# Second turn of a fused two-block kernel: weight rests in pieces, VectorE waits for the row factors, one division moved

**Trace summary.** How to read it: one execution, slowest core, us unless ns; L and a number is a source line. 1 busy time by engine, 2 the same in 40 slices (tenths; PEclk the granted TensorE clock), 3 DMA queues, 4 the chain that set the end, 5 groups by cost and what they waited for, 6 DMA issues and landing times.

```text
span 727.6 us, 13039 instructions
## 1 busy us (share of the span) xinstructions
PE 697.1 (96%) x4548; PEld 595.7 (82%) x4548; DVE 527.1 (72%) x983; ACT 371.8 (51%) x710; POOL 360.4 (50%) x362
## 2 busy tenths in 40 slices
PE   7998798999999999999999999999999999998996
PEld 7887686888878888888878888898878888787885
DVE  3877986776877677785877678784877678798432
ACT  6665526743475536753366545754366535624231
POOL 3014614654539265554548265463638355385354
PEclk9999999999999999999999999999999999999999
DMA  7810000201211011110112011110022010011121
GB/s 231 249 30 1 1 30 1 74 30 30 73 31 60 28 31 61 68 34 29 39 62 59 14 43 58 59 43 15 28 59 86 14 43 29 30 45 44 59 67 50
DMA packets 31875, 37.04 MB, mean 51 GB/s; under 512 B 2958, under 2 KB 23140, under 8 KB 31844
## 3 DMA queue, kind: packets, MB, share of 16 engines
q1 hardware_dynamic: 31844, 36.63, 15.9%
HBM read 32.30 MB, written 4.33 MB: 50 GB/s over the span
## 4 chain that ended last, share of the span: by engine, by line
PE 70%; DVE 7%; POOL 4%; issue 3%; ACT 1%; DMA 1%; POOLq 0%; DVEq 0%; ACTq 0%
PE gate_ps L506 18%; PE sums L506 17%; PE up_ps L506 16%; PE transit L506 9%; PE transit L498 3%; POOL hid_l L1214 2%; POOL act_sb L1223 2%; PE transit L595 2%; PE transit L615 2%; PE transit L639 1%; DVE wk L1505 1%; DVE act_sb L1470 1%; DVE act_sb L1472 1%; PE transit L626 1%; PE transit L529 1%
## 5 line engine op out<-in xcount | busy, mean ns | idle before, releaser
L1214 POOL TENSOR_TENSOR hid_l<-act_sb,hid_h 128x512 fp32r<-128x512 f32 x120 | 161.9, 1349 | 180.8 <-ACT hid_h L996 180.7
L1470 DVE SCALAR_TENSOR_TENSOR act_sb<-act_sb,gate_ps 128x512 f32<-128x512 f32 (+1 forms) x128 | 86.7, 678 | 115.1 <-ACT act_sb L978 115.0
L996 ACT ACTIVATE hid_h<-act_sb 128x512 fp32r<-128x512 f32 (+1 forms) x128 | 80.4, 628 | 99.5 <-POOL act_sb L1223 80.8
L1223 POOL TENSOR_TENSOR act_sb<-act_sb,late 128x512 f32<-128x512 f32 x64 | 94.9, 1483 | 56.4 <-DVE act_sb L1472 53.4
L506 PE MATMUL sums<-down_h,hid_h 128*128 128x256 f32 x320 | 91.7, 286 | 3.2 <-POOL hid_l L1214 3.2
L506 PE MATMUL sums<-down_h,hid_l 128*128 128x256 f32 x320 | 90.6, 283 | 0.0
L506 PE MATMUL sums<-down_l,hid_h 128*128 128x256 f32 x320 | 90.6, 283 | 0.0
L1472 DVE TENSOR_TENSOR act_sb<-act_sb,up_ps 128x512 f32<-128x512 f32 x120 | 82.4, 687 | 4.1
L978 ACT ACTIVATE act_sb<-gate_ps 128x512 f32<-128x512 f32 x80 | 47.2, 590 | 72.4 <-PE up_ps L506 61.2
L506 PEld LDWEIGHTS sums<-down_h,hid_h 128*128 128x128 f32 x320 | 60.8, 190 | 7.7 <-issue 4.9
L506 PEld LDWEIGHTS sums<-down_l,hid_h 128*128 128x128 f32 x320 | 61.0, 191 | 2.0
(11 more groups left out here) (209 smaller groups left out, 1716.5 us busy)
## 6 DMA issues: line engine op xcount, KB each, us to landing
late<-combine_rows SPq DMA_DIRECT2D x64, 256.0 KB, 3.1
ctx_tok<-in_ctx SPq DMA_DIRECT2D x8, 512.0 KB, 3.9
xa<-in_x SPq DMA_DIRECT2D x7, 512.0 KB, 3.5
out_x<-late SPq DMA_DIRECT2D x7, 512.0 KB, 3.2
wk<-in_L_ffn_w SPq DMA_DIRECT2D x2, 682.0 KB
down_raw<-in_L_ffn_w_down SPq DMA_DIRECT2D x1, 1024.0 KB, 7.9
gate_raw<-in_L_ffn_w_gate SPq DMA_DIRECT2D x2, 512.0 KB, 6.9
up_raw<-in_L_ffn_w_up SPq DMA_DIRECT2D x2, 512.0 KB, 5.1
```

The costliest lines, as they stand in the source:

```text
L996: nc.scalar.activation(hid_h[0:n, pos], act_sb[0:n, pos], ACT.Copy).then_inc(hid_h_set, 1)
L1214: nc.gpsimd.tensor_tensor(hid_l[:, pos], act_sb[:, pos], hid_h[:, pos].bitcast(F32), ALU.subtract).then_inc(hid_l_set, 1)
L1223: nc.gpsimd.tensor_tensor(act_sb[:, pos], act_sb[:, pos], comb_sb[:, pos], ALU.mult).then_inc(weighted, 1)
L1470: nc.vector.scalar_tensor_tensor(mine, mine, 1.0, gate_ps[pos][0:hidden_rows(chunk)], ALU.add, ALU.mult).then_inc(gated_one, 1)
```

**Starting point.**

- median of 3 runs: 729.66 us (729.22 to 730.37)
- profiled execution: 729.41 us, span 727.6 us
- mean granted TensorE clock: 0.998
- busy: PE / DVE / ACT / POOL: 697.1 / 527.1 / 371.8 / 360.4 us
- share of the span: PE / DVE / ACT / POOL: 96% / 72% / 51% / 50%
- chain that ended last: PE 70%, DVE 7%, POOL 4%, issue 3%, ACT 1%, DMA 1%

**Reference program.**

```python
x = x + tanh(g_xattn[0]) * attention(layernorm(x), ctx)      # 8 batches of 128 rows, 512 + 128 keys
x = x + tanh(g_ffn[0])   * dense(layernorm(x))               # silu(x w1) * (x w3), then w2; ternary weights, 682 hidden
x = x + tanh(g_xattn[1]) * wkv(w, u, layernorm(x), ctx)      # a recurrence with decay over the 64 rows
x = x + tanh(g_ffn[1])   * experts(layernorm(x))             # shared expert + the two best of 8
```

**Patch.** In `second`, on VectorE alone: the rest of the gate weights is made in five pieces of 128 x 512 where it stood as one operation, and the rest of the up weights is no longer made there but in pieces (2, 1 and 2) between the gates of the dense layer. After the second statistics of stage A, VectorE waits until GpSimd has made the row factors; only then follow the sum and the first division of the second half of the recurrence, and the first quotient. The last division, with the values and the quotient after it, comes behind the rests of z1.

```diff
+            def low_pieces(name, first, count):
+
+                raw, high_part, low_part = parts[name]
+                if first == 0:
+                    dve.wait_ge(high_set, HIGHS[name])
+                for n in range(first, first + count):
+                    piece = slice(n * TOK, (n + 1) * TOK)
+                    last = nc.vector.tensor_tensor(low_part[:, piece], raw[:, piece], high_part[:, piece].bitcast(F32), ALU.subtract)
+                if (first + count) * TOK == MW:
+                    last.then_inc(mix_low_set, 1)
+
@@ second @@
                 statistics(t, "W", 1, x2, bn_w, mv_w)
                 dve.wait_ge(shift_done["W"], t.count("W", 2, 1))
-                for name in ("gate", "up"):
-                    low_weights(name)
+                low_pieces("gate", 0, 5)
                 dve.wait_ge(scan_set, 1)
                 for h in range(KH):
                     scan_keys(t, h)
@@ second @@
                 add_attention(t)
                 wait_taken(dve, t, "A", "wo0", "wo1")
                 statistics(t, "A", 2, rows, bn_a, mv_a)
-                quotient(t, 0)
+                dve.wait_ge(shift_done["A"], t.count("A", 2, 2))
                 add_to_sum(t, 1)
                 divide(t, 1, 0)
+                quotient(t, 0)
+                low_parts(t, "A", "z1T", za_h, za_l, za_h_set, KH, 2 * KH)
                 divide(t, 1, 1)
                 add_to_values(t, 1)
-                low_parts(t, "A", "z1T", za_h, za_l, za_h_set, KH, 2 * KH)
                 quotient(t, 1)
                 gate(t, ("A", 0))
                 add_recurrence(t)
                 wait_taken(dve, t, "W", "yT0", "yT1")
                 statistics(t, "W", 2, x2, bn_w, mv_w)
-                for c in range(1, HC - 2):
-                    gate(t, ("A", c))
+                gate(t, ("A", 1))
+                gate(t, ("A", 2))
+                low_pieces("up", 0, 2)
+                gate(t, ("A", HC - 3))
                 low_parts(t, "W", "z3T", zm_h, zm_l, zm_h_set, 0, KH)
+                low_pieces("up", 2, 1)
                 gate(t, ("A", HC - 2))
+                low_pieces("up", 3, 2)
                 gate(t, ("A", HC - 1))
                 low_tail(t)
                 route(t)
```

**Estimate beforehand.** TensorE, 96% busy, bounds the whole, but in the second turn it waits for VectorE's chain. 1.6 + 0.8, less 0.5 for the wait for y and contention, makes 1.9 us: 727.8 us, range 726.6 to 729.2.

**Outcome.** The kernel now needs 0.59% less time.

The changed kernel took 725.5 us (724.94 to 725.92, 6 runs) against 730.0 us (6 runs) of the kernel before: a ratio of 0.9941, 95% interval 0.9925 to 0.9957, so 4.3 us less. In a second comparison on one chip it took 727.19 against 729.92 us, 0.9961 (0.9943 to 0.9979), by this ratio 2.85 us less. The profiled execution has a span of 723.8 us, 3.8 us less.

What follows compares the result with a forecast made beforehand.

Steps and rivals of the forecast that it cites:

- moving the up rest: Second turn, ahead of the scores' maximum: of the 3.88 us leaving VectorE, only about 1.6 us can come back.
- letting VectorE wait for the row factors: After the second statistics: GpSimd's first two operations fall from 0.56 and 0.71 to 0.20 us each, saving 0.87 us.
- TensorE's wait for the last quotient and contention: Dense layer of the second turn: the wait for y and contention with GpSimd take 0.5 us off the sum.
- the moment at which TensorE's scores end: Second turn: scores end at 86.22, the maximum started at 87.91, so only about 1.6 us can come back.
- the gate rest in pieces: Second turn, ahead of the maximum: the prediction names no effect of this cut and gives it no term.
- The last division behind z1's rests: Dense layer: a division of about 1.7 us ends the last quotient near 104.5; TensorE waits 0.8 us.
- The up pieces in the dense layer: Five pieces, 0.65 to 0.8 us each, mostly in VectorE's idle time; first two can stretch GpSimd's rest by some tenths.
- The rival in which all 3.88 us come back: Pieces before the gates slow GpSimd's rests; 3.88 us return against 2.4 saved, time 731.1; chance of slower 0.07.

Runs made afterwards that it cites:

- the order alone: Kernel before with only VectorE's wait for the row factors and the moved division changed; 728.88 against 729.31 us, ratio 0.9990 (0.9975 to 1.0005).

**Why the prediction was wrong in size.**

The forecast was 1.9 us faster, to 727.8 us: 1.6 for moving the up rest, 0.8 for letting VectorE wait for the row factors, less 0.5 for TensorE's wait for the last quotient and contention. The direction was right; the size was too small. What the traces show of the change is 2.92 us, all of it in the second turn: 55.47 us before, 52.55 and 52.54 us in two profiled executions after. The step that failed: the moment at which TensorE's scores end was taken as fixed, and cutting the gate rest into pieces was put at nothing. In truth the scores hung on an operation of GpSimd that VectorE's one long gate rest held up (3.84 us for 1.29). The cut brings the scores 1.2 us forward in the turn and is worth 0.80 us; with all of the change but this cut the turn lasted 53.35 us.

- **Moving the up rest: right.** The forecast said that only about 1.6 us of the rest's 3.88 us could come back at the scores' maximum, since TensorE's scores would then be awaited. With the up rest moved alone, the maximum came 1.65 us earlier, the turn became 1.59 us shorter, and VectorE stood idle 1.04 us until the scores came.
- **The term that was mis-sized: the gate rest in pieces, 0 in the sum, 0.80 us measured.** The scores' end hung on GpSimd, which was held up by VectorE. Beside one VectorE operation of 3.88 us, GpSimd's second context rest (`ctx_hl`, which TensorE's next products read) took 3.84 us; alone such an operation takes 1.29. TensorE's next products waited 1.34 us for it. The two engines go by turns, one operation each, and in pieces VectorE's turns are short: both GpSimd rests together take 2.96 us for 5.09, TensorE's products come 1.15 us earlier in the turn, GpSimd's next two operations take 2.85 us for 5.86, and the scans that stood beside those take 2.36 us for 4.31. VectorE's time on the rest rises from 3.88 to 7.25 us, most of it waiting through GpSimd's four operations (five such pieces with no GpSimd operation beside them took 3.08 us). That it pays depends on the up rest being gone: with both rests in pieces where they stood, the maximum came 0.6 us later than before. With the whole change but the gate rest in one operation, GpSimd's second rest took 3.85 us again, and the turn was 0.80 us longer.
- **Waiting for the row factors: right.** 0.87 us was saved (1.59 us for 2.46, with 0.20 us each in place of 0.56 and 0.71), as forecast. So the forecast reckoned with VectorE holding GpSimd up at these small operations, and not at the second context rest, where GpSimd lost 2.55 us.
- **The last division behind z1's rests: right on the spot, too dear at the end.** TensorE waits 0.83 us for the last quotient, forecast 0.8. For this wait and contention the sum took off 0.5 of 0.8, leaving 0.3 us; the wait for the row factors and the moved division together were worth 0.53 us, read from two runs that differ in them alone.
- **The up pieces in the dense layer: all but free.** They take 1.80 + 0.68 + 1.67 = 4.15 us, in time in which VectorE had mostly stood idle; with the up rest moved alone, 1.59 of the 1.65 us won at the maximum reached the end of the turn. It was expected that the first two would stretch GpSimd's rest of chunk 1; instead that rest took its usual 1.29 us, and VectorE's piece waited (1.19 us for 0.68). The rival in which all 3.88 us come back did not happen.

The measured median, 725.5 us, lies below the forecast's range of 726.6 to 729.2. The 2.92 us of the turn, taken off the 729.66 us before, would be 726.7, just inside it. Of the 4.3 us by the ratio of the first comparison, 2.9 are seen in the turn; the second comparison of the same kernel gave 2.85. Whole times of the variants lie near their turns: 727.84 us with the up rest moved alone, 728.88 with the order alone and 727.24 with the gate rest left whole, against 729.31, so 1.5, 0.4 and 2.1 us less, where the turns say 1.6, 0.5 and 2.1; but the intervals of the first two include no change at all. The rest, about 1.4 us, was not shown to come from the change. In the profiled pair, 0.95 us of the 3.8 are one fall of the clock, far behind the changed code: windows of 8.90 us at a mean granted clock of 0.81 before and of 8.10 us at 1.00 after hold nearly the same work (65 and 68 products). The idea that the clock falls less often with the change found no support: 6 of 12 executions lay over 2 us above the fastest, against 9 of 23 before. What set the six first runs so low stays open.

The Trainium skill's page "SBUF — State Buffer", section "SBUF: two separate sides", says that a VectorE operation with two SBUF inputs and a GpSimd operation that reads SBUF hold a port pair exclusively, each for the whole instruction, and that the loser fully blocks. The traces agree: GpSimd's second context rest, started 1.17 us after VectorE's 3.88 us operation, ended 1.13 us after it, close to the 1.29 us that such an operation takes.

**What to carry to other kernels.**

Before a wait is counted as the floor of a gain, look at what holds up the engine that is waited for: here the scores that VectorE would wait for were themselves late because of VectorE's long operation. Where a trace shows VectorE and GpSimd holding each other up, the length of a single operation is what the other engine waits for, so a long one that nobody needs soon can be worth cutting up, even if VectorE's total rises; here it paid 0.80 us once VectorE had slack, and cost 0.6 us at the maximum while the second rest still stood there. And read effects of some tenths of a per cent from the stretch of the trace where the change acts, since the executions of one kernel here spread over 4 us.

**What the runs showed of the hardware that was not expected.**

In these traces, when GpSimd waits for the end of a VectorE operation, it goes next, ahead of VectorE's next piece: the pieces of the gate rest take between 0.68 and 1.76 us, the long ones being those that wait through a GpSimd operation, as in these lines of the changed kernel (narrow windows between 73 and 76 us). GpSimd's second context rest, waiting from 74.49, ends at 76.21, and VectorE's second piece (75.00, 1.76 us long) only 0.55 us after that:

```profile
73.33 1.75 DVE L1331 TENSOR_TENSOR gate_l<-gate_raw,gate_h 128x512 fp32r<-128x512 f32 x1 [1.70 <-POOL shift_w L1196]
74.49 1.72 POOL L1208 TENSOR_TENSOR ctx_hl<-keys,ctx_hl 128x512 fp32r<-128x512 f32 x1
```

The scans are held up in the same way: 4.31 us for two beside GpSimd, 2.36 us when GpSimd had finished. And the same wait of TensorE, 1.8 us for the softmax, was followed by 7.4 us at a granted clock of 1.00 (2.4 GHz) in the profiled execution of the kernel before, and by 7.4 us at a mean of 0.77, between its two levels, in a kernel that had changed only later work. The wait and the window before:

```profile
90.44 0.66 PE L604 MATMUL transit<-ident,ctx_tok 128*128 128x128 f32 x4 [1.80 <-ACT ctx_tok L933]
```

```profile
90.40:97.80 7.40, 7.34 (x63) 6.33 (x64) 7.12 (x19) 0.60 (x1) 1.03 (x2) 1.00 0.01 2
```
